# State-space drive products on TensorE for two batches, and layer-norm scaling on ScalarE for four of six norms

**Profiler page.** The page is one execution under the profiler, slowest core; times in us unless marked ns, Lnnn a source line. Parts: engine busy times, 40 slices in busy tenths (PEclk is TensorE's granted clock), DMA queues, the critical chain, the costliest instruction groups (busy, mean ns, idle before and its releaser), DMA issues.

```text
span 688.3 us, 9644 instructions
## 1 busy us (share of the span) xinstructions
PE 583.3 (85%) x3204; PEld 436.5 (63%) x3204; DVE 451.5 (66%) x1241; ACT 424.1 (62%) x1101; POOL 104.4 (15%) x100
## 2 busy tenths in 40 slices
PE   3459992527897999999999999999999999999960
PEld 1225671314565777786687787777787888766960
DVE  2799999999968988977787876443336323454116
ACT  2646674432763979994699995768775878531210
POOL 0000110232230112320122231000002000111015
PEclk9779996657569999999899999999999999999995
DMA  7232582121111212201112100000003700052013
GB/s 253 85 78 74 172 255 62 31 92 37 58 29 40 74 38 59 68 13 30 30 55 55 32 1 1 5 2 1 1 1 109 308 1 1 17 198 77 24 46 115
DMA packets 32369, 45.20 MB, mean 66 GB/s; under 512 B 5528, under 2 KB 27824, under 8 KB 31664
## 3 DMA queue, kind: packets, MB, share of 16 engines
q1 hardware_dynamic: 30688, 40.69, 18.8%
q0 software_dynamic: 768, 2.10, 1.0%
q10 hardware_dynamic: 864, 1.80, 0.8%
HBM read 41.30 MB, written 4.33 MB: 66 GB/s over the span
## 4 chain that ended last, share of the span: by engine, by line
PE 76%; DVE 12%; issue 4%; ACT 3%; DMA 2%; POOL 1%; SPq 0%; ACTq 0%; POOLq 0%; DVEq 0%
PE o_psum L707 8%; PE psum L725 8%; PE psum L716 8%; PE psum L740 8%; PE psum L734 4%; PE psum L587 3%; PE psum L812 3%; PE psum L780 3%; PE psum L461 2%; PE psum L601 2%; PE psum L647 2%; PE psum L583 2%; DVE state L984 2%; PE psum L453 2%; PE psum L497 2%
## 5 line engine op out<-in xcount | busy, mean ns | idle before, releaser
L1253 ACT ACTIVATE arena_two<-psum 128x256 f32<-128x256 f32 (+1 forms) x240 | 102.6, 457 | 61.8 <-PE psum L740 24.2
L984 DVE TENSOR_TENSOR_SCAN state<-decay,drive 128x512 f32<-128x512 f32 x64 | 80.6, 1259 | 1.1 <-ACT decay L1337 1.0
L1559 POOL TENSOR_TENSOR y_sum<-y_sum,state 128x512 f32<-128x512 f32 x42 | 57.8, 1376 | 134.6 <-DVE state L992 134.2
L1143 DVE CUSTOM_DVE_ANT_0 arena_two<-psum,arena_two 128x256 f32<-128x256 f32 x128 | 48.9, 419 | 42.6 <-PE psum L725 42.2
L725 PE MATMUL psum<-ctx_t,arena_two 128*128 128x256 f32 x256 | 68.4, 390 | 3.2 <-ACT arena_two L1253 3.1
L740 PE MATMUL psum<-xx_feat,arena_two 128*128 128x256 f32 x256 | 68.1, 389 | 2.1 <-ACT xx_feat L1253 2.1
L707 PE MATMUL o_psum<-arena_two 128*128 128x256 f32 x256 | 67.3, 385 | 1.2 <-ACT arena_two L1253 1.1
L716 PE MATMUL psum<-arena_two 128*128 128x256 f32 x256 | 66.5, 382 | 0.1
L1337 ACT ACTIVATE decay<-delta,a_neg 128x255 f32<-128x255 f32 x128 | 57.4, 510 | 12.3 <-DVE state L984 12.3
L1451 ACT ACTIVATE arena_two<-arena_two 128x256 f32<-128x256 f32 x128 | 63.7, 504 | 2.1 <-DVE arena_two L1143 2.0
L1253 ACT ACTIVATE arena_one<-psum 128x512 f32<-128x512 f32 (+1 forms) x84 | 43.8, 557 | 31.8 <-PE psum L647 8.1
(11 more groups left out here) (213 smaller groups left out, 1060.5 us busy)
## 6 DMA issues: line engine op xcount, KB each, us to landing
bc_all<-bc_dram SPq DMA_DIRECT2D x128, 128.0 KB, 2.9
arena_one<-in_w SPq DMA_DIRECT2D x2, 2816.0 KB, 16.4
arena_two<-in_w SPq DMA_DIRECT2D x1, 3072.0 KB, 11.9
arena_two<-in_wx_q SPq DMA_DIRECT2D x8, 256.0 KB, 3.6
arena_two<-in_wx_o SPq DMA_DIRECT2D x8, 256.0 KB, 3.9
arena_one<-in_x_t SPq DMA_DIRECT2D x1, 1024.0 KB, 6.1
x_tok<-in_x SPq DMA_DIRECT2D x1, 1024.0 KB, 8.1
delta<-xd_dram SPq DMA_DIRECT2D x1, 1024.0 KB, 5.4
```

The source lines that it names most:

```text
L984: V.tensor_tensor_scan(state[:, k % NSTATE, :, :].rearrange("p e s -> p (e s)"), decay[:, k % NB, :, :].rearrange("p e s -> p (e s)"), dri ...
L1143: V.tensor_tensor_reduce(px[:, j, qt, :], ps[:, qt * S:(qt + 1) * S], mask_add[:, b, :], -XSCALE, 3e38, ALU.add, ALU.min, x_nmax[:, j, qt: ...
L1253: return A(dst, src, ACT.Copy).then_inc(*(signal or sg["act_step"]).inc())
L1559: G.tensor_tensor(y_sum[:, :, :], state[:, (k - 1) % NSTATE, :, :] if i == 4 else y_sum[:, :, :], state[:, k % NSTATE, :, :], ALU.add).the ...
```

**Old kernel.**

- time, median of 3: 691.76 us
- profiled execution, its time and its span: 690.14 us, span 688.3 us
- busy over the span: TensorE 583.3, VectorE 451.5, ScalarE 424.1, GpSimd 104.4 us
- busy in the first 220 us: TensorE 145.2, VectorE 184.1, ScalarE 113.8 us
- busy from 220 to 660 us: TensorE 432.3 of 440 us
- chain that ended last, by engine: PE 76%, DVE 12%, issue 4%, ACT 3%, DMA 2%

**Computes.**

```python
x = layernorm(x + attn0(x))              # stage attn0: attention over the batch axis
x = layernorm(x + ssm(ctx, z=x))         # stages ssm_front, ssm
x = layernorm(x + ffn0(x))               # stage moe0: 2 of 8 small experts
x = layernorm(x + attn1(x))              # causal attention with rotary positions, 16 heads
x = layernorm(x + xattn(x, ctx, mask))   # cross attention, 16 heads of 128
x = layernorm(x + moe(x))                # route, shared, experts; norm "final"

# ssm, for each time step t (e: 256 channels, n: 16 states):
dA = exp(d_t[..., None] * A)
state = state * dA + (d_t * u_t)[..., None] * B_t[:, None, :]
y_t = einsum('ben,bn->be', state, C_t)
```

**Modification.** For batches 0 and 1 (`FORM` "P" and "Q") the drive product is formed on TensorE: the front turns `du` so that tokens lie on the partitions and makes B by tokens; ScalarE scales the identity by each column of B into two diagonals of 128 tokens; TensorE multiplies, four products of 128 columns for each state, into a bank of the ring, and the scan reads its drive from there. For batch 0 the rows of C are also made by TensorE, two at a time, in the bank `o_psum`, and batch 0's sum goes to GpSimd. Scaling of the norms of attn0, ssm, moe0 and final moves to ScalarE as scale and bias, with the negative scaled mean from two more GpSimd instructions. The tiles are laid out anew, the weights of attn1 are loaded earlier on the SyncE queue, and `ORDER` is another one.

```diff
-DRIVE = "DDDD"
-SEEN = "DDDD"
-ADD = "TPPP"
+SCALE = {"attn0": "AAAA", "ssm": "AAAA", "moe0": "AAAA", "attn1": "DDDD", "xattn": "DDDD", "final": "AAAA"}
+FORM = "PQSS"
+ADD = "PPPP"
...
+        du_tok = [drive[:, i, :, :] for i in range(2)]
+        diag = bc_all[:, 0:2, 0, :].rearrange("p n (t s) -> p n t s", t=2)
...
 # TensorE, ssm
+                    if FORM[b] != "S" and i < DS:
+                        n = i
...
+                        pe.wait_ge(*sg["diag_ready"].nth(2 * (b * DS + n) + 1))
+                        ps = psum.take(pe, "drive", b, n)
+                        for et in range(2):
+                            for tt in range(2):
+                                ins = mm(ps[:, et * S + tt * P:et * S + (tt + 1) * P],
+                                         du_tok[b][:, tt, et * P:(et + 1) * P], diag[:, n % 2, tt, :],
+                                         start=True, stop=True)
+                        ins.then_inc(*psum.filled.inc())
+                    if FORM[b] == "P" and i % 2 == 0 and 2 <= i <= DS:
+                        n = i - 2
+                        if n:
+                            pe.wait_ge(*seen(b * DS + n - 1))
+                        for m in range(2):
+                            ins = mm(o_psum.banks[0][:, m * S:(m + 1) * S],
+                                     ident[0:2 * DS, DS + n + m:DS + n + m + 1].broadcast_to([2 * DS, P]),
+                                     bcd_of(b)[0:2 * DS, :], start=True, stop=True)
+                        ins.then_inc(*sg["c_row_ready"].inc())
...
 # VectorE, ssm
-                    if i < DS and DRIVE[b] == "D":
+                    if i < DS and FORM[b] == "S":
...
+                        by_pe = FORM[b] != "S"
+                        driven_by = (psum.get(v, "drive", b, k % DS)[:, :] if by_pe else
+                                     drive[:, k % NB, :, :].rearrange("p e s -> p (e s)"))
...
 # ScalarE, ssm
+                        if n >= 2:
+                            act.wait_ge(*psum.full("drive", b, n - 2))
...
+                        for tt in range(2):
+                            A(diag[:, n % 2, tt, :], ident[:, :], ACT.Copy,
+                              scale=b_tok[b][:, tt, n:n + 1]).then_inc(*sg["diag_ready"].inc())
...
 # ScalarE, norms
+            def norm_scale(i, stage, b, done, k=0):
+
+                if SCALE[stage][b] == "A":
+                    act.wait_ge(*sg["rstd_ready"].nth(i))
+                    for h in range(2):
+                        A(x_tok[:, 2 * b + h, :], ln_r[:, k, h, :], ACT.Identity, bias=ln_nm[:, k, h:h + 1],
+                          scale=ln_rs[:, k, h:h + 1]).then_inc(*done.inc())
...
 # GpSimd, norms
+                if by_act:
+                    G.tensor_scalar(ln_nm[:, k, :], ln_mv[:, k, :, 0], -1.0, None, ALU.mult).then_inc(
+                        *sg["pool_step"].inc())
+                    pool.wait_ge(*last())
+                    G.tensor_tensor(ln_nm[:, k, :], ln_nm[:, k, :], ln_rs[:, k, :], ALU.mult).then_inc(
+                        *sg["rstd_ready"].inc())
...
 # ScalarE, ssm_front
-                if b == B - 1:
-
-                    act.wait_ge(*psum.full("v0", NT - 1))
-                    act.wait_ge(*sg["delta_ready"].nth(B - 1))
-                    for i in range(B):
-                        act.wait_ge(*sg[f"bc_stored{i}"].nth(0, 16))
-                    for dst, name in ((w_qk1, "w_qk1"), (w_v1, "w_v1"), (w_o1, "w_o1")):
-                        nc.scalar.dma_start(dst, a[name]).then_inc(*sg["ld_attn1"].inc(16))
+                if FORM[b] != "S":
+                    drain(du_tok[b], "du_tok", b)
...
 # SyncE
             load_bc(0)
+            load(w_qk1, a["w_qk1"], "ld_attn1")
+            load(w_v1, a["w_v1"], "ld_attn1")
+            load(w_o1, a["w_o1"], "ld_attn1")
```

More of the change, by code:

```diff
@@ L138 @@
 ORDER = """
[L139 to L168, removed]
@@ L174 @@
-    route 3 2, shared 0 2, shared 1 1, route 3 2, shared 1 4
+    ssm_front 0 6, attn0 0 1, ssm_front 0 1, ssm_front 1 1, ssm 0 1, attn0 0 1, ssm_front 1 1, attn0 0 2,
+    ssm_front 1 1, ssm 0 2, attn0 0 1, ssm 0 9, attn0 0 1, ssm 0 2, attn0 0 1, ssm 0 1, ssm_front 1 2,
+    ssm 0 1, ssm_front 1 1, fold 0 1, ssm 0 2, attn0 0 1, fold 0 2, ssm_front 1 1, ssm_front 2 1, ssm 0 1,
+    ssm_front 2 1, ssm 0 1, attn0 1 1, ssm 0 1, ssm_front 2 1, ssm 0 1, ssm_front 2 1, ssm 0 1,
+    ssm_front 2 1, attn0 1 1, ssm_front 2 2, moe0 0 1, attn0 1 2, moe0 0 3, attn0 1 1, moe0 0 1, attn0 1 2,
@@ new lines @@
+    ssm 1 2, moe0 0 1, ssm 1 1, moe0 0 1, ssm_front 3 1, moe0 0 1, attn0 1 1, ssm 1 1, ssm_front 3 1,
+    moe0 0 2, attn0 2 1, fold 0 1, ssm_front 3 1, attn0 2 1, ssm 1 11, moe0 0 1, ssm 1 3, attn0 2 1,
+    ssm_front 3 1, attn0 2 1, ssm 1 1, attn1 0 1, ssm_front 3 1, attn1 0 1, ssm 1 1, attn0 2 2, ssm 1 1,
+    ssm_front 3 1, attn1 0 1, ssm 1 1, fold 0 1, attn1 0 4, ssm 1 1, attn0 2 1, attn1 0 2, attn0 2 1,
+    attn0 3 2, moe0 1 1, attn0 3 1, moe0 1 1, attn1 0 1, moe0 1 1, attn1 0 1, moe0 1 1, attn1 0 2, ssm 2 1,
@@ new lines @@
+    moe0 1 1, attn0 3 1, attn1 0 4, ssm 2 1, attn0 3 1, attn1 0 1, ssm 2 1, fold 0 1, attn0 3 2, moe0 1 2,
+    attn1 0 1, attn0 3 1, attn1 0 1, moe0 1 1, fold 0 2, moe0 1 1, attn1 0 1, ssm 2 1, moe0 1 1, xattn 0 7,
+    moe0 1 1, xattn 0 2, attn1 1 1, xattn 0 3, ssm 2 1, attn1 1 1, xattn 0 1, attn1 1 2, xattn 0 1,
+    ssm 2 1, xattn 0 1, ssm 2 1, xattn 0 2, attn1 1 3, xattn 0 2, ssm 2 1, xattn 0 2, ssm 2 1, attn1 1 1,
+    xattn 0 1, ssm 2 1, xattn 0 1, attn1 1 1, ssm 2 1, xattn 0 2, ssm 2 1, xattn 0 2, ssm 2 1, attn1 1 2,
@@ new lines @@
+    ssm 2 1, attn1 1 2, xattn 0 1, ssm 2 2, attn1 1 3, xattn 0 1, attn1 1 1, ssm 2 3, xattn 0 1, attn1 1 1,
+    xattn 0 1, ssm 2 2, attn1 1 1, xattn 0 1, ssm 2 1, xattn 0 4, ssm 2 1, ssm 3 1, attn1 1 1, moe0 2 1,
+    xattn 0 1, moe0 2 1, xattn 0 3, attn1 1 1, moe0 2 3, xattn 0 1, moe0 2 2, xattn 0 3, xattn 1 4,
+    moe0 2 1, xattn 1 3, moe0 2 1, xattn 1 1, moe0 2 1, xattn 1 3, ssm 3 1, xattn 1 2, moe0 2 1, ssm 3 1,
+    xattn 1 2, ssm 3 1, attn1 2 1, xattn 1 2, ssm 3 1, attn1 2 1, ssm 3 1, xattn 1 1, attn1 2 1, xattn 1 1,
@@ new lines @@
+    ssm 3 1, xattn 1 2, ssm 3 1, xattn 1 2, ssm 3 1, xattn 1 1, attn1 2 2, xattn 1 1, ssm 3 1, attn1 2 2,
+    ssm 3 1, attn1 2 2, ssm 3 1, xattn 1 2, ssm 3 1, attn1 2 2, ssm 3 1, attn1 2 2, xattn 1 1, ssm 3 1,
+    attn1 2 1, ssm 3 1, attn1 2 2, xattn 1 1, attn1 2 1, ssm 3 2, xattn 1 1, ssm 3 1, attn1 2 1, xattn 1 1,
+    ssm 3 1, attn1 2 1, ssm 3 1, xattn 1 1, ssm 3 1, xattn 1 1, ssm 3 1, attn1 2 1, xattn 1 2, attn1 2 1,
+    xattn 1 2, moe0 3 1, xattn 1 1, moe0 3 1, xattn 1 2, moe0 3 1, xattn 1 3, moe0 3 1, xattn 1 1,
@@ new lines @@
+    xattn 2 1, moe0 3 1, xattn 2 2, moe0 3 1, xattn 2 1, moe0 3 1, xattn 2 1, moe0 3 1, xattn 2 1,
+    moe0 3 1, xattn 2 2, moe0 3 1, xattn 2 4, moe0 3 1, xattn 2 2, attn1 3 1, xattn 2 2, attn1 3 1,
+    xattn 2 1, attn1 3 1, xattn 2 2, attn1 3 4, xattn 2 2, attn1 3 2, xattn 2 1, attn1 3 2, xattn 2 1,
+    route 0 1, attn1 3 1, xattn 2 5, attn1 3 1, route 0 1, xattn 2 2, attn1 3 1, route 0 1, xattn 2 1,
+    attn1 3 2, xattn 2 1, attn1 3 1, xattn 2 1, attn1 3 1, xattn 2 1, attn1 3 1, xattn 2 2, attn1 3 1,
@@ L293, in decoder @@
         qk_rot = one([2, 4 * D])
-        rot_b = one([2 * D])
         q_feat = one([4, S])
         k_feat = one([4, S])
[L298 to L301, removed]
+        neg_max = one([2, 8])
+        o_den = one([2, HEADS])
+        b_tok_one = one([2, DS])
+        on_qkv0 = one([4096])
+        on_ssm = one([3158])
+        in_qkv0, in_qkv0_again = view_of(on_qkv0, 4096)
+        x0_feat = in_qkv0([KD, T])
+        w_qkv = in_qkv0([KD, 3 * D])
+        in_qkv0_again()
+        b_tok_zero = on_qkv0[:, 3584:3584 + 2 * DS].rearrange("p (t n) -> p t n", t=2)
+        p_qk = in_qkv0([2, 12, P])
+        v_aug = in_qkv0([2, HEADS, 32])
+        rot_b = p_qk[:, 0, 0:4, :].rearrange("p a b -> p (a b)")
+        in_ssm, in_ssm_again = view_of(on_ssm, 3158)
+        in_pt = in_ssm([DI])
+        x_pt = in_ssm([2, 2 * DS + DR])
+        dt_pt = in_ssm([DI])[2 * DS:2 * DS + DR, :]
+        x_pad = in_ssm([2, S + DC - 1])
+        tmp_a = in_ssm([2, S])
+        tmp_b = in_ssm([2, S])
+        bcd = in_ssm([T])[0:2 * DS + DR, :]
+        in_ssm_again()
+        p_t0 = in_ssm([2, 4, S])
+        p_t1 = in_ssm([2, 4, P])
         o_heads = qk_rot[:, 0, :].rearrange("p (b s) -> p b s", b=4)
         o_norm, o_feat = k_feat[:, 0:KD, :], q_feat[:, 0:KD, :]
-        neg_max = one([2, 8])
-        o_den = one([2, HEADS])
         one_again()
@@ L399, in bc_rows, with b_row, c_row, scanned @@
             return bc_dram[:, :, b, :].rearrange("j n s -> (j n) s")
+        def b_row(k):
+            return k - DS * sum(f != "S" for f in FORM[:k // DS])
+        def c_row(k):
+            return k - DS * FORM[:k // DS].count("P")
         def drive_row(k):
-            return drive_rows[k % NBC].nth(k // NBC, 16)
+            return drive_rows[b_row(k) % NBC].nth(b_row(k) // NBC, 16)
```

(118 more changed lines are left out.)

118 lines of the change are left out of this document (63 added, 55 removed).

**Forecast.** The prediction took VectorE to bound the middle of the front and TensorE to be full from 300 to 400 us. Relief of 29 us plus 4 us for early weights, less 11 us, made 22 us: 670 us, range 650 to 689.

**After the run.** The kernel needs nearly the same time, 0.49% more.

The kernel after takes 695.42 us (median of 20 runs, 691.9 to 704.45) against 691.47 us for the kernel before (20 runs, 688.59 to 695.8). The ratio is 1.0049, with a 95% interval of 1.0033 to 1.0066: slower by half a per cent, where 670 us and a range of 650 to 689 us had been predicted. Three of the 20 executions after were slow ones (703.85 to 704.45 us, at a lower granted clock), and the ratio leaves them out. The profiled execution has a span of 691.9 us.

A forecast was written before the change was run, and what follows sets the result against it.

The forecast's parts named there:

- 29 us off the engine that binds: Front, VectorE: loses drive products of two batches, 22.8 us, and scaling of eight early norms, 6.5 us.
- The 11 us that I gave back: Estimated cost of a new ScalarE-TensorE-VectorE round per state, C rows reusing one bank, and two more GpSimd steps per norm.
- 23 us more in 75 us of idle time: Front, TensorE: loses 18.8 us of identity sums, gets 35 us of products and some 7 us of C rows.
- the 22 us of gain: Whole kernel: the forecast saving, 29 + 4 - 11 us, giving 670 us.
- 6.5 us for their scaling on ScalarE: Eight early norms (attn0, ssm 0 and 1, moe0 0 and 1): 16 x 0.409 us of scaling off VectorE.
- I counted 4 us: Second attention's weights: their load, 4.03 us just before its first product, leaves the chain of waits by loading early.
- The way to the other side: Front: low TensorE clock, 128 products at twice 0.275 us, attention work behind diagonal waits; 700 us; slower overall had 0.18.

The follow-up runs named there:

- the burst: The kernel after's own order, with 11 steps of ssm 1 in a row: 695.42 us; with batch 1's drive products back on VectorE, 715.52 us.

**Why the prediction was wrong.**

**The main cause.** The front did more work on TensorE, but only the added work: none of the old work was drawn ahead. From 260 us on TensorE is nearly full whatever is changed: it was idle behind 260 us for 28.9 to 32.0 us in all ten profiled executions, whose spans go from 687.9 to 731.7 us. So the time is set by the TensorE work that is left at that point, and the change left 401.4 us against 399.4 us before. In the first 260 us TensorE was busy for 29.7 us more (213.6 against 184.0 us); the added drive products alone took 40.6 us there, against 18.8 us for the sums that are gone.

**Where VectorE's freed time went.** Up to batch 1's first scan it became idle time: that scan began at 108.8 us against 107.3 us before, although VectorE had 70.5 us of work until then against 85.2 us. There the chain of work that ended last, added up by engine, went over VectorE for 12.8 us against 41.0 us before, and over TensorE and ScalarE for 86.1 us against 53.8 us. From there to the second attention it went into scans: all 16 of batch 1 were begun ahead of that attention's first product instead of 7, 9 more at 1.89 us or 17 us, and the product came at 148.9 us against 150.2 us. Behind that product the kernel after took 543.0 us against 538.1 us, TensorE busy for 501.3 us against 495.6 us of it: 48 records of the products that fold weights (`fold`), all of them ahead of it before, now come behind it.

**What an earlier attention was worth.** Nothing by itself. With batch 1's states spread between the attention steps its first product came at 134.6 us and the kernel took 722.4 us, 27 us over the burst; with batch 1's drive products on VectorE as well it came at 123.5 us, and the kernel took 708.3 us. A drive product on TensorE waits for a diagonal from ScalarE, and what stands behind it in TensorE's queue waits with it; these waits came to 22.2 us from 126 to 194 us. The Trainium skill says the same of the queue ("TensorE: Matmul & The Clock Gate", Step-by-step: what each phase is for): only weight loads are pulled ahead, while matmuls stay in program order. The trace agrees: score products stand behind the waiting drive products, and VectorE waited 13.3 us for them. With batch 1's products on VectorE the burst took 715.5 us, so the spread order costs time against the burst only with these products in TensorE's queue. In the burst VectorE needs 1.89 us a state and TensorE has 1.16 us to do, so the waits stay short. Only one other order was tried, by hand; whether some third order would gain from the relief stays open.

**The step that failed: 29 us off the engine that binds, counted one for one.** I took the busiest engine of one stretch of the front, VectorE with 19 of 20 us, for what sets the front's length. With VectorE's products of two batches cut out, and nothing added on TensorE, VectorE lost 15.3 us and the kernel only 6 us (685.3 against 691.2 us). In its profiled execution the attention's first product stayed at 150.9 us, behind the weights' transfer, which waits for the last front's work on other engines, and VectorE's idle time ahead of it rose from 24.7 to 36.2 us. That VectorE is 95% busy in a stretch did not say which of its operations the next stage waits for; and it was not the busiest throughout, since TensorE was busy for 20.0 of 20 us at 80 to 100 us, before and after. The 11 us that I gave back for the new round through ScalarE, TensorE and VectorE came from no row, and no run measures that round alone.

**The volume on TensorE.** I expected 23 us more in 75 us of idle time. It was 31 us over the first 220 us, and the idle time took it up. The drive products took 40.6 us and not 35: I had priced them with a row of turns, whose 128x128 products leave one record each where these leave two. The rows of C took 9.6 us and not 7, and the front's products for B by tokens and its turns of du, 4.2 us, had been left out. There was room by the sum for the 31 us and for the 22 us of gain as well; but idle time on TensorE gives a gain only if old work is ready to go into it. With these products in bf16 their busy time went from 40.6 to 17.8 us and the time did not change (696.6 us), while TensorE's wait for diagonals rose by 8.3 us and its granted clock in one stretch fell from 0.91 to 0.50. What the volume costs at the higher clock is not shown.

**The norms.** I counted 6.5 us for their scaling on ScalarE. With all scaling put back on VectorE, the kernel after took 696.7 us: nothing was gained or lost by it. One scaling takes 0.60 us on ScalarE against 0.41 us on VectorE.

**The early load of the weights.** I counted 4 us. The wait for it, 15.1 us on TensorE, is gone, and the product behind it came only 1.3 us sooner, since the burst stands there instead.

**The way to the other side.** The stated one was TensorE waiting in order for diagonals with attention work behind them, at a low clock, and 700 us. The kernel after ended near that time, but not by that way: its waits for diagonals came to 16.4 us in the first 220 us, in 18 waits, the longest 1.7 us, and TensorE's clock there was 0.87 against 0.79 before. The waiting in order is real, and the spread order shows it, at 1.04 of the time before.

**Worth of the parts.** In the order of the change, with the drive products back on VectorE, the kernel took 733.4 us, of which 21 us are scans slowed by GpSimd; in the order of before, with the norms and the layout alone, 711.2 us. Each order suits the placing it was made with, so the worth of a part can't be read off by undoing it alone.

**What to carry to other kernels.**

Before counting relief of a busy engine, ask which operation the next stage waits for, and whether the freed time moves that one; an engine can be 95% busy with work that could as well run later. Where one engine is full to the end, count how much of its work is left when it becomes full: a front gains only by drawing that work ahead, and work added to it there takes the place. A product moved into TensorE's queue brings its waits along and holds what stands behind it, so it fits into a burst and not between other products.

**What the runs showed of the hardware that I had not expected.**

The scan has two inputs of 128x512. With one of them in PSUM it took 1.19 to 1.22 us in all 32 cases of the kernel after, 22 of them with a GpSimd sum beside it. With both in SBUF and a GpSimd sum already running it took 2.27 us, and the sum 1.64 us instead of 1.27 us. The Trainium skill has the mechanism ("SBUF — State Buffer", SBUF: two separate sides): VectorE with two SBUF inputs and GpSimd contend for one pair of ports as an exclusive lock. The trace agrees: with batch 1's products on VectorE, a sum runs from 142.08 to 143.72 us, and the scan that began at 142.52 us ends 1.07 us behind it, about what a scan takes alone. So part of the 20 us that batch 1's move to TensorE gains in the burst (695.4 against 715.5 us) is this collision avoided, and not the product itself: 11 scans at 1.07 us more are 12 us.

Work taken off TensorE can come back in part through its clock: with bf16 drive products its busy time at 40 to 60 us went from 17.04 to 13.83 us, the granted clock from 0.91 to 0.50, and the rows of C, which had not been changed, from 9.6 to 15.6 us.
